# A 1024-point Hadamard product taken as one of 512 for both halves, with sum and difference on VectorE

**Trace summary.** One profiled execution on the slowest core, in us unless ns is written; L12 is line 12 of the kernel. 1 busy time (PEld: TensorE's weight loads), 2 busy tenths in 40 slices (PEclk: granted clock), 3 DMA queues, 4 the chain that ended last, 5 costly groups with the idle time before them and its releaser, 6 DMA issues.

```text
span 2279.9 us, 55710 instructions; the slowest of 8 cores (2240.5 to 2279.9 us)
## 1 busy us (share of the span) xinstructions
PE 1950.5 (86%) x21064; PEld 1129.4 (50%) x21064; DVE 1429.4 (63%) x1978; ACT 1171.8 (51%) x1731; POOL 512.2 (22%) x508
## 2 busy tenths in 40 slices
PE   5899967777777777664899999979999999999998
PEld 4444325545554554533566666644444444444443
DVE  3699885657666666623677777655655565556553
ACT  5688967567765766522444445414333333333331
POOL 0012004343333433312554555510000000000000
PEclk8899979789888888876999999999999999999999
DMA  6798637565656655599899998793113111221121
GB/s 179 181 221 178 135 104 206 153 176 160 190 145 164 185 143 169 133 241 255 261 259 267 262 270 261 240 273 105 47 47 83 57 47 47 79 61 47 38 47 47
DMA packets 285155, 351.23 MB, mean 154 GB/s; under 512 B 205872, under 2 KB 207280, under 8 KB 277728
## 3 DMA queue, kind: packets, MB, share of 16 engines
q1 hardware_dynamic: 251840, 218.49, 34.6%
q0 software_dynamic: 33056, 129.17, 21.5%
HBM read 265.02 MB, written 86.32 MB: 154 GB/s over the span
## 4 chain that ended last, share of the span: by engine, by line
PE 47%; DVE 22%; issue 14%; ACT 10%; DMA 3%; SPq 3%; POOL 1%; DVEq 1%; ACTq 0%; POOLq 0%
PE banks L2204 13%; PE banks L2217 10%; DVE cv_sb L575 7%; PE banks L1036 6%; PE banks L1624 3%; PE banks L1006 2%; SPq L1567 2%; DVE vo_sb L1797 2%; PE banks L1002 1%; PE banks L1105 1%; PE banks L2142 1%; ACT osq_sb L1722 1%; DMA xt_sb<-xtok 1%; ACT pre_sb L475 1%; PE banks L1053 1%
## 5 line engine op out<-in xcount | busy, mean ns | idle before, releaser
L2293 ACT ACTIVATE g_sb<-banks,xs_sb 128x512 bf16<-128x512 f32 x128 | 87.9, 687 | 328.0 <-PE banks L2204 307.1
L2204 PE MATMUL banks<-tg_sb,xqT_sb 128*128 128x512 fp8e4 x1024 | 242.1, 379 | 0.0
L2204 PE MATMUL banks<-tu_sb,xqT_sb 128*128 128x512 fp8e4 x1024 | 241.9, 379 | 0.0
L575 DVE SCALAR_TENSOR_TENSOR cv_sb<-pre_sb,convs_sb,cv_sb 128x2048 f32<-128x2048 f32 x96 | 226.5, 2359 | 19.6 <-ACT cv_sb L487 10.3
L2217 PE MATMUL banks<-td_sb,hT_sb 128*128 128x512 fp8e4 x1024 | 225.7, 379 | 0.0
L2413 DVE SCALAR_TENSOR_TENSOR h_sb<-banks,xs_sb,g_sb 128x512 bf16<-128x512 f32 x128 | 95.9, 750 | 133.1 <-ACT g_sb L2293 70.3
L1036 PE MATMUL banks<-gw_sb,xnb_sb 128*128 128x512 bf16 x512 | 154.7, 463 | 18.5 <-issue 9.1
L2204 PEld LDWEIGHTS banks<-tu_sb,xqT_sb 128*128 128x128 bf16 x1024 | 100.2, 98 | 120.8
L2217 PEld LDWEIGHTS banks<-td_sb,hT_sb 128*128 128x128 bf16 x1024 | 99.6, 98 | 117.5
L2204 PEld LDWEIGHTS banks<-tg_sb,xqT_sb 128*128 128x128 bf16 x1024 | 98.4, 98 | 114.0 <-issue 0.4
L1514 POOL TENSOR_SCALAR wr_sb<-wr_sb,thr_sb 128x1024 f32<-128x1024 f32 x96 | 119.7, 1248 | 87.1 <-DMA wr_sb<-wg 37.3
(11 more groups left out here) (283 smaller groups left out, 3958.4 us busy)
## 6 DMA issues: line engine op xcount, KB each, us to landing
wf_sb<-wg SPq DMA_DIRECT2D x16, 1024.0 KB, 7.6
wf_sb<-wu SPq DMA_DIRECT2D x16, 1024.0 KB, 6.6
wf_sb<-wd SPq DMA_DIRECT2D x16, 1024.0 KB, 5.9
wr_sb<-wg POOLq DMA_DIRECT2D x32, 512.0 KB, 9.0
wr_sb<-wu POOLq DMA_DIRECT2D x32, 512.0 KB, 8.9
wr_sb<-wd POOLq DMA_DIRECT2D x32, 512.0 KB, 6.7
xt_sb<-xtok SPq DMA_DIRECT2D x16, 512.0 KB, 4.4
xt_sb<-ffw POOLq DMA_DIRECT2D x16, 512.0 KB, 5.4
```

The lines of the kernel that those rows point to most:

```text
L575: V.scalar_tensor_tensor(cv, pre[:, i:i + T], convs_t[:, jj * 4 + i:jj * 4 + i + 1], cv, OP.mult, OP.add).then_inc(*ve.done("cv", jj))
L2204: mm = T_.matmul(pb[bank], xqT_t[c % 2][:, k * 128:(k + 1) * 128], wt, start=(k == 0), stop=(k == NCH - 1))
L2293: S.activation(g_t[n % 2], pb[n % 2], AF.Silu, scale=xs_t[s % 2][:, 3:4]).then_inc(*ac.done("gs", s, n))
```

**Old kernel.**

| what | value |
|---|---|
| time before, median of 3 runs | 2285.3 us (2272.93 to 2287.28) |
| profiled execution: its time / span of its slowest core | 2281.48 us / 2279.9 us |
| spans of the 8 cores | 2240.5 to 2279.9 us |
| busy share over the span: TensorE, VectorE, ScalarE, GpSimd | 86%, 63%, 51%, 22% |
| first and last wait of VectorE for H of a tile (16 tiles) | 1086.5 and 1500.7 us |
| mean granted TensorE clock, die 0 / die 1 | 0.928 / 0.930 |

**Computes.**

```python
o = o.reshape(B, T, VAL) @ o_proj_w.T        # "OP", 2048 -> 1024
attn = o @ out_proj_w.T                      # "OU", 1024 -> 1024
x = _layernorm(x + attn)                     # x2
xh = x @ H          # H: Hadamard 1024 / sqrt(1024), H = [[h, h], [h, -h]]
scale = clip(max(abs(xh), -1), 1e-5) / 7
xq = clip(round(xh / scale), -8, 7) * scale  # rounded rows
x = _layernorm(x + xq @ ternary(weight).T)   # "F", then x3
# then x3 @ Wv + bv ("V") and x3 @ (Wq Wk^T) ("T") for the local attention
```

**Change tried.** H uses the structure of the matrix: four matmuls for each half of the inputs, both with the same matrix of 512, put h·x_low into bank 6 and h·x_high into bank 7. ScalarE copies bank 7 to SBUF (`hb`), VectorE writes the sum and the difference to SBUF (`xh`, 1024 numbers of 4 bytes in a row), and the maximum and the rounding read `xh`. The transposes XQ go to bank 3, behind OU half 0 instead of ahead of it. ScalarE copies the second half of OP's result (`y0`) ahead of its rounding step instead of behind it. The matrix in SBUF shrinks from 8192 to 2048 bytes a partition, and the new buffers lie in the room that this leaves.

```diff
-    hpm_t = high("hpm", 8192, F8)
+    hpm_t = high("hpm", 2048, F8)
+    xh_t = high("xh", 1024, F32)
+    hb_t = high("hb", 512, F32)
...
-        G.dma_start(out=hpm_t, in_=d_hpm[:, :]).then_inc(*wmb["hpm"].done())
+        G.dma_start(out=hpm_t.rearrange("p (k o) -> p k o", k=4),
+                    in_=d_hpm.rearrange("p (k o) -> p k o", k=8)[:, 0:4, 0:512]).then_inc(*wmb["hpm"].done())
...
                 for half in range(2):
-                    tok_major(6 + half, x2f_t, hpm_t, half, ("H", b, half))
+                    for k in range(4):
+                        o = (4 * half + k) * 128
+                        mm = T_.matmul(pb[6 + half], x2f_t[:, o:o + 128], hpm_t[:, hs(k, 512)],
+                                       start=(k == 0), stop=(k == 3))
+                    mm.then_inc(*pe.done("H", b, half))
             if 0 <= a < NT:
                 if a:
                     T_.wait_ge(*ac("y0", a - 1, 1))
+                if b > 0:
+                    T_.wait_ge(*ac("xqf", b - 1))
                 feat_major(3, opw_t, oT_t[a % 2], 16, 4, ("OP", a, 1))
...
-            if 0 <= b < NT:
-                T_.wait_ge(*ve("xq", b))
-                transposes(1, xq_t, ("XQ", b))
             if 0 <= a < NT:
...
                 tok_major(0, y0_t, outw_t, 0, ("OU", a, 0), ac("y0", a, 1))
-                if 0 <= b:
-                    T_.wait_ge(*ac("xqf", b))
+            if 0 <= b < NT:
+                T_.wait_ge(*ac("y0", min(a, NT - 1), 1))
+                T_.wait_ge(*ve("xq", b))
+                transposes(3, xq_t, ("XQ", b))
+            if 0 <= a < NT:
                 tok_major(1, y0_t, outw_t, 1, ("OU", a, 1))
...
             if 0 <= b < NT:
-                S.wait_ge(*ve("hs", b))
-                S.activation(yq_t, banks[:, 6 * 512:8 * 512], AF.Identity, bias=M23,
-                             scale=hq_t[:, 4 + b % 2:5 + b % 2]).then_inc(*ac.done("yq", b))
+                S.wait_ge(*pe("H", b, 1))
+                S.activation(hb_t, pb[7], AF.Copy).then_inc(*ac.done("hb", b))
             if 0 <= a < NT:
                 S.wait_ge(*pe("OP", a, 1))
                 S.activation(y0_t[:, 512:1024], pb[3], AF.Copy).then_inc(*ac.done("y0", a, 1))
+            if 0 <= b < NT:
+                S.wait_ge(*ve("hs", b))
+                S.activation(yq_t, xh_t, AF.Identity, bias=M23,
+                             scale=hq_t[:, 4 + b % 2:5 + b % 2]).then_inc(*ac.done("yq", b))
             signs(s, 1)
             if 0 <= b < NT:
                 S.wait_ge(*pe("XQ", b))
-                S.activation(xqf_t, pbb[1], AF.Copy).then_inc(*ac.done("xqf", b))
+                S.activation(xqf_t, pbb[3], AF.Copy).then_inc(*ac.done("xqf", b))
...
-                V.wait_ge(*pe("H", b, 1))
-                V.tensor_reduce(hq_t[:, 2:3], banks[:, 6 * 512:8 * 512], AX.X, OP.max,
+                V.wait_ge(*ac("hb", b))
+                V.tensor_tensor(xh_t[:, 0:512], pb[6], hb_t, OP.add).then_inc(*ve.done())
+                V.tensor_tensor(xh_t[:, 512:1024], pb[6], hb_t, OP.subtract).then_inc(*ve.done())
+                V.wait_ge(*ve.last())
+                V.tensor_reduce(hq_t[:, 2:3], xh_t, AX.X, OP.max,
                                 apply_absolute_value=True).then_inc(*ve.done())
```

**Predicted.** A loop of waits through VectorE, 26.86 us a turn, was taken as the bound, not TensorE's work. Terms of 1.2 + 0.1 + 0.7 - 1.74 = 0.26 us over some 15 steps gave +4 us: 2288 us, range 2267 to 2304, 8 in 10.

**Effect.** Run time stayed within half a per cent, up by 0.37%.

| | before | changed |
|---|---|---|
| median of 20 runs each | 2276.91 us | 2287.59 us |
| ratio to the kernel before, 95% interval | | 1.0037 (1.002 to 1.0054) |
| profiled execution, span of its slowest core | 2279.9 us | 2289.4 us |
| mean granted TensorE clock, die 0 / die 1 | 0.928 / 0.930 | 0.917 / 0.925 |

The change makes the kernel 0.37% slower, about 8 us. The medians hold runs of every kind; the ratios compare undisturbed runs with each other, here and in all experiments.

What follows compares the result with a forecast made beforehand.

Steps and rivals of the forecast that it cites:

- The saved matmul time does not count.: TensorE's H product: eight of 16 matmuls go, 1.81 us a step, but beside the loop, so the step gains nothing.
- OU half 0 ahead of the transposes shortens the loop by 1.74 us.: OU before XQ on TensorE: half of the 3.47 us product leaves the chain of waits, 1.74 us a step.
- Sum and difference take 1.2 us, the hand-over 0.1.: VectorE ahead of the maximum: two operations reading PSUM add 1.2 us to the loop, hand-over about 0.1 us, an estimate.
- 0.7 us more for the copy of one half product.: VectorE's sum and difference wait for ScalarE's copy hb, which ends near 1337.65; the maximum had started at 1336.97: 0.7 us more.
- 0.26 were forecast: The whole loop: 1.2 + 0.1 + 0.7 - 1.74 = 0.26 us longer a step.
- only lengthens the wait for xq: TensorE ahead of XQ: the 1.81 us a step saved in H only makes the idle there, 1.57 us a step, longer.
- The rival that ScalarE's sign pass would hold up the norm by up to 1.1 us a step: Norm's rstd on ScalarE waits up to 1.1 us more, on the loop: 2306 us; chance of slower by over 1%: 0.09.

**Why the prediction was right, and where it missed.**

The main cause, outright: the eight matmuls that the change takes from the Hadamard product were beside a loop through VectorE. What the order of OU gives that loop, the copy, sum and difference take from it, so that at full clock a step lasts 27.21 us after and 27.09 before. Most of the 0.4% that are left comes from TensorE's clock: it idles 3.28 us a step instead of 1.38 (medians at full clock), and 36 of 80 steps hold a fall to 1.2 GHz instead of 3. With the product done twice, which fills the idle and leaves the rest, falls came down to 8 of 80 and the kernel took 1.0003 of the time before, against 1.0037.

- **The saved matmul time does not count.** Right. With copy, sum and difference left out the step fell to 25.98 us, no shorter on average than the 26.00 us of the kernel that had the new order and the whole product. Adding the saved work back cost nothing.
- **OU half 0 ahead of the transposes shortens the loop by 1.74 us.** Right in the mechanism. The stretch from the transposes to the end of OU went from 4.06 to 2.33 us. Alone the order brought 1.17 us a step (27.17 to 26.00) and 0.92% of the kernel, as TensorE's own work of 25.4 us then ends the gain.
- **Sum and difference take 1.2 us, the hand-over 0.1.** The maximum started 1.40 us after the sum, so nearly right. **0.7 us more for the copy of one half product.** The wait for it was 0.61 us.
- **Not in the sum:** the last step of the rounding went from 1.33 to 0.69 us. It had run beside a pass of GpSimd in 112 of 128 cases, and in none after the change: it now starts 3.14 us after the start of that pass, against 1.02 before, when the pass has ended. A part came back, 0.36 us ahead of the sum, mainly for two reasons: the rows x2 are written later in some steps (below), and the pass now lies on the writing of x3 in 46 of 128 tiles, 4 before, which then takes 1.15 instead of 0.81 us. At full clock 0.12 us a step were lost where 0.26 were forecast; that these are so close is in part luck, as two terms that were not in the sum, -0.66 and +0.36 us, partly cancel. The Trainium skill, "SBUF — State Buffer", section "SBUF: two separate sides", says that VectorE in a two-port mode and GpSimd take turns at a shared port pair, one blocking the other; the 1.33 us with overlap and 0.69 us without agree with that.
- **The saving "only lengthens the wait for xq", the rounded rows.** This is the step that failed. The longer wait was seen, but priced at nothing. Behind it the clock fell: eight matmuls of OU half 1 took 3.04 us after an idle of 2.51 us, where the same eight of half 0 took 1.89. In all the falls cost 0.60 of the 0.72 us that a mean step lost. With the new product but the old order the idle was 4.96 us and every one of 80 steps showed a fall, 30.73 us long, and the kernel was 1.77% slower. The kernels with more idle in a step show more falls; each pair gives the median idle of TensorE in us (at full clock where there are such steps) and the steps of 80 with a fall: new order alone 0.00, 2; product done twice 1.35, 8; kernel before 1.38, 3; filler ahead of the transposes 1.66, 11; copy, sum and difference left out 1.67, 10; changed kernel 3.28, 36, and once more 3.11, 31; new product with the old order 4.96, 80. The Trainium skill, "TensorE: Matmul & The Clock Gate", section "The HAM clock gate", says that the half clock is the default state and that activity is what releases it; the trace agrees, by this series.
- **The rival that ScalarE's sign pass would hold up the norm by up to 1.1 us a step** came, but seldom. In the kernel before the row x2 was written 3.75 us after the addition in all 80 steps. In the changed kernel that is so in 50; in 6 a sign pass held up the norm and ScalarE's step came about 0.9 us late, and 24 more were late by some 0.3 us for a reason that stays open. On average it is 0.16 us a step. It doesn't explain the loss: with the product done twice x2 came as late (30 of 80 steps, the same mean) and the kernel took 1.0003.
- **The time.** 2288 us was forecast and 2287.6 measured, but part of that is luck: the forecast started from a median of three runs, 2285.3 us, and the kernel before has a median of 2276.9 over twenty. As a ratio the forecast was 1.0012 and the result 1.0037. The missing part is the clock term of 0.60 us a step, 6 us over the ten steps that were read.

The two parts by themselves, +1.77% and -0.92%, add up to +0.85% and not to 0.37%; with their intervals that difference is only just at the edge of the noise, but in the steps it is plain, where +3.56 and -1.17 us add up to +2.39 and not to +0.72. The traces say why: the product alone pays the half clock in every step, and the order alone can't use all that it gives, as TensorE becomes the limit.

How much the falls cost in the kernel's time is shown only by the doubled product, and there the intervals just touch (1.002 to 1.0054 against 0.9982 to 1.0025). A filler right ahead of the transposes lowered the falls from 31 to 11 of 80 but moved the time by less than the runs can tell (1.0033 to 1.0011, overlapping intervals), as it made the steps at full clock 0.23 us longer (27.12 to 27.35).

**What to carry to other kernels.**

Before taking work from an engine, look at what ends the wait behind it: here the matmuls were off the loop and the three operations that replaced them on it. Of a change in two parts, time each part alone: this one hides a gain of 0.92% under a loss. And when TensorE isn't the limit, count its idle, not only its work: work taken off it can lower its clock just ahead of the matmuls that are on the path.

**What the runs showed of the hardware.**

- Added TensorE work can be free, and here the steps even got shorter: with 1.7 us more of matmuls a step the mean step went from 27.89 to 27.29 us.
- The clock fell behind idles of about 2.5 us, and in the kernel before three times behind one of 2.0 to 2.2 us, but not behind each of them: 44 of 80 steps of the changed kernel idled 3.28 us in all (median) and kept the full clock.
- A VectorE operation of 128x1024, SBUF to SBUF, 4-byte to 2-byte, takes 1.33 us beside a GpSimd pass and 0.69 us alone. That GpSimd pass, which also lay on the tail of the VectorE operation ahead, took 1.80 instead of 1.13 us. Which operation is hit depends on moments that any change of the order moves.
- Printed durations of back-to-back matmul pieces overlap by about 0.17 us each; adding them up gave 26.9 us for 25.4 us of work, which was enough to miss that the order alone would bring 0.9%.
